# Attention, expert choice and mixture of experts in one kernel: packed loads with x first, biases as matrix products, and shorter tails at the norms

## What was changed

- The loads: x and the mask are one load, which comes first; the transposed context and Wk are the second; Wq with both gate weights the third; then Wv and the context. The biases and gains are one row of a zeroed tile, loaded once from ScalarE's queue. TensorE spreads them with a float32 product whose stationary tile is a row of ones over zeros; those products start the accumulation of the k and q projections (and of the logits of the last mixture). The bias of v is no longer added to v: GpSimd adds it, times its gain, to the tokens.
- k and q are cut into parts straight from PSUM. q is cut as four heads and twelve heads, in place of eight and eight; in both attentions only the first group of four is turned ahead of the list, the other three inside it at steps 1, 3 and 5 in place of idle products. The product for v moves partly, and its scaling wholly, into the start of attention 0.
- "O" of the first three groups comes at steps 18, 19 and 21 of the list. VectorE takes the sums of the norm by columns as each part of the tokens is ready.
- For the first choice of experts the tokens are centred only. The logits are scaled by 1/sigma inside the exponential, and the tokens by ScalarE afterwards, ahead of the gather.
- The last scatter goes to two banks of its own, one per tile, and the sum of the earlier three is added before it. Four of the fourteen high parts of the last mixture's weights are made by ScalarE after q of layer 1 in place of before it.

`high`, `rest_of` and `middle_low` are the three steps of the former `parts`: high part to bf16, the rest, middle and low parts.

```diff
+TURN_O = (18, 19, 21)
+TURN_Q = (1, 3, 5)
+WARM_START, WARM, WARM_ROUND = 9, 3, 3
...
-KEYS_BY = (("act", "dve", "act", "dve"), ("act", "act", "act", "act"))
+KEYS_BY = (("act", "dve", "act", "act"), ("act", "act", "act", "act"))
...
-TWO_HALVES = (slice(0, NH // 2), slice(NH // 2, NH))
+FIRST_REST = (slice(0, GH), slice(GH, NH))
...
                 ORDER.append(("A", n // GH, n % GH))
-                if 0 < n < LAG:
-                    ORDER.append(("W", 0, 0))
+                if n in TURN_Q:
+                    ORDER.append(("Q", 1 + TURN_Q.index(n), 0))
+                elif n < LAG:
+                    ORDER.append(("W", n, 0))
...
                 if h == 1 and g > 0:
                     ORDER.append(("V", g - 1, 0))
+                if n in TURN_O:
+                    ORDER.append(("O", TURN_O.index(n), 0))
             if n % GH == 0 and 0 < n <= NH:
                 ORDER.append(("M", n // GH - 1, 0))
-        ORDER += [("O", 0, 0), ("O", 1, 0), ("V", NG - 1, 0), ("O", 2, 0), ("O", 3, 0)]
+        ORDER += [("V", NG - 1, 0), ("O", 3, 0)]
...
         def _(sp):
-            sp.dma_start(ctxT_s[:], ctxT).then_inc(loaded["ctxT"], 16)
-            sp.dma_start(wk_s[:], wk).then_inc(loaded["wk"], 16)
-            sp.dma_start(xs[:], x).then_inc(loaded["x"], 16)
-            sp.dma_start(bk_s[:], bk.partition_broadcast(P)).then_inc(loaded["bk"], 16)
-            sp.dma_start(wq_s[:], wq).then_inc(loaded["wq"], 16)
-            sp.dma_start(maski[:], mask).then_inc(loaded["mask"], 16)
-            for dst, src in ((graw[:, 0:2], g_xattn), (graw[:, 2:4], g_ffn)):
-                sp.dma_start(dst, src.partition_broadcast(P)).then_inc(loaded["gains"], 16)
-            for dst, src in ((bq_s, bq), (bv_s, bv)):
-                sp.dma_start(dst[:], src.partition_broadcast(P)).then_inc(loaded["bias"], 16)
+            sp.dma_start(xm_s[:], xm).then_inc(loaded["xm"], 16)
+            sp.dma_start(ck_s[:], ck).then_inc(loaded["ck"], 16)
+            sp.dma_start(wqg_s[:], wqg).then_inc(loaded["wqg"], 16)
             sp.dma_start(wv_s[:], wv).then_inc(loaded["wv"], 16)
-            sp.dma_start(gw0[:], gate0).then_inc(loaded["gate0"], 16)
             sp.dma_start(ctx_s[:], ctx).then_inc(loaded["ctx"], 16)
...
-            pool.wait_ge(A[0]["q_lo"], len(TWO_HALVES))
+            pool.wait_ge(A[0]["q_lo"], len(FIRST_REST))
+            ready()
+            for i in range(2):
+                const(pool.affine_select(out=head_row[:], in_=head_row[:], compare_op=ALU.not_equal, fill=1.0,
+                                         base=-LOW * i, pattern=[[-1, GH], [0, P]], channel_multiplier=1))
+                ready()
+            assert done[0] == N_CONST, done[0]
+            pool.wait_ge(bv_ok, 1)
+            pool.wait_ge(xn_ok[0], TT)
+            pool.tensor_tensor(xs, xs, bcast(bv_tg, 1, TT), ALU.add).then_inc(xs_ok, 1)
+            pool.wait_ge(A[0]["m_ok"], NG)
...
-            act.wait_ge(loaded["gains"], 32)
-            act.activation(tg[:], graw[:], ACT.Tanh).then_inc(tg_ready, 1)
+            act.wait_ge(const_dve, N_VECS)
+            act.dma_start(vecs[0:1, :], vectors).then_inc(loaded["vecs"], 16)
+            act.wait_ge(tg_ps, 1)
+            act.activation(tg[:], bank(SPREAD)[:, 0:4], ACT.Tanh).then_inc(tg_ready, 1)
             turned_norm()
-            act.wait_ge(k32_ok, TT)
-            copies(0, "k", k32, rk, k_nat, K_PLACES, ALL_HEADS)
-            act.wait_ge(loaded["bias"], 32)
+            copies(0, "k", part(k_nat, K_PLACES[0], ALL_HEADS[0]), rk, k_nat, K_PLACES, ALL_HEADS)
+            take_k(0, TURN[0], 0)
+            q_hi = part(q_nat, Q_PLACES[0], ALL_HEADS[0])
+            copies(0, "q", q_hi, rq, q_nat, Q_PLACES, FIRST_REST[:1])
+            copies(0, "q", q_hi, rq, q_nat, Q_PLACES, FIRST_REST[1:], 1)
+            take_k(0, TURN[2], 2)
+            take_q(0, 1)
+            take_k(0, TURN[3], 3)
+            take_q(0, 2)
             act.wait_ge(tg_ready, 1)
-            act.activation(bv_s[:], bv_s[:], ACT.Copy, scale=tg[:, 0:1]).then_inc(bias_ok, 1)
-            take_k(0, TURN[:1])
-            act.wait_ge(A[0]["q32_ok"], TT)
-            copies(0, "q", q32, rq, q_nat, Q_PLACES, TWO_HALVES)
-            take_k(0, TURN, 1)
+            act.wait_ge(const_dve, N_DVE)
+            act.wait_ge(v_ps, TT)
+            act.activation(v_aug[0][:, :, :, 0:W], bank(VALUES_PS).rearrange("p (t h w) -> p t h w", t=TT, w=W), ACT.Copy, scale=tg[:, 0:1])\
+               .then_inc(v_ok, 1)
+            act.wait_ge(bv_ps, 1)
+            act.activation(bv_tg, bank(SCORE_K[0])[:, 0:D], ACT.Copy, scale=tg[:, 0:1]).then_inc(bv_ok, 1)
+            take_q(0, 3)
...
-            act.activation(lg[:], lg[:], ACT.Exp).then_inc(ex_ok, 1)
+            act.wait_ge(rs_ok[1], 1)
+            for t in range(TT):
+                act.activation(lg[:, t, :], lg[:, t, :], ACT.Exp, scale=rs[1][:, 1, t:t + 1]).then_inc(ex_ok, 1)
+            for t in range(TT):
+                act.activation(xn2[:, t, :], xn2[:, t, :], ACT.Copy, scale=rs[1][:, 1, t:t + 1]).then_inc(xn_ok[1], 1)
...
+            high_parts(0, NE1 + 2)
             act.wait_ge(A[1]["q32_ok"], TT)
             act.wait_ge(A[0]["qt_ps"], NG)
-            copies(1, "q", q32, rq, q_nat, Q_PLACES, TWO_HALVES)
+            copies(1, "q", q32, rq, q_nat, Q_PLACES, FIRST_REST)
+            for g in range(NG):
+                take_q(1, g)
+            high_parts(NE1 + 2, len(PIECES))
             attention(1)
...
+            def columns(i, part_no):
+                g0, n = OUT_PARTS[part_no]
+                dve.wait_ge(A[i // 2]["x_ok"], part_no + 1)
+                for t in range(TT):
+                    chain.add(dve.bn_stats(st[i][:, t, part_no, :], xs[:, t, GH * W * g0:GH * W * (g0 + n)]))
+            def gathered(i):
+                dve.wait_ge(dve_step, chain.n)
+                for t in range(TT):
+                    dve.bn_aggr(mv[i][:, t, :], st[i][:, t].rearrange("p a b -> p (a b)")).then_inc(mv_ok[i], 1)
             def norm(i, dst):
...
+            def first_queries(layer, src):
+                high(dve, layer, "q", src, q_nat, Q_PLACES, FIRST_REST[0])
+                rest_of(dve, layer, "q", src, rq, q_nat, Q_PLACES, 0, FIRST_REST[0])
+                middle_low(dve, chain, layer, "q", rq, q_nat, Q_PLACES, 0, FIRST_REST[0])
+                high(dve, layer, "q", src, q_nat, Q_PLACES, FIRST_REST[1])
+                take_q(layer, 0)
+                rest_of(dve, layer, "q", src, rq, q_nat, Q_PLACES, 1, FIRST_REST[1])
...
+                stats = 2 * layer + 1
+                take_o(0)
+                take_o(1)
                 add_output(*OUT_PARTS[0])
-                take_o(NG - 1)
-                for g0, n in OUT_PARTS[1:]:
-                    add_output(g0, n)
-                dve.wait_ge(a["x_ok"], len(OUT_PARTS))
+                take_o(2)
+                columns(stats, 0)
+                add_output(*OUT_PARTS[1])
+                take_o(3)
+                columns(stats, 1)
+                add_output(*OUT_PARTS[2])
+                columns(stats, 2)
+                gathered(stats)
...
-            dve.wait_ge(loaded["bk"], 16)
-            for t in range(TT):
-                dve.wait_ge(k_ps, t + 1)
-                dve.tensor_tensor(k32[:, :, t, :], heads(bank(SCORE_K[t])[:, 0:D]), heads(bk_s[:]), ALU.add).then_inc(k32_ok, 1)
-                if t == 0:
-                    norm(0, lambda t: xn[:, t, :])
-            dve.wait_ge(k32_ok, TT)
-            parts(dve, chain, 0, "k", k32, rk, k_nat, K_PLACES, ALL_HEADS)
-            def value(t):
-                dve.wait_ge(bias_ok, 1)
-                dve.wait_ge(v_ps, t + 1)
-                dve.scalar_tensor_tensor(out=v_aug[0][:, t, :, 0:W], in0=heads(bank(SCORE_K[t])[:, D:2 * D]), scalar=tg[:, 0:1],
-                                         in1=heads(bv_s[:]), op0=ALU.mult, op1=ALU.add).then_inc(v_ok, 1)
-            dve.wait_ge(loaded["bias"], 32)
-            for t in range(TT):
-                dve.wait_ge(q_ps, t + 1)
-                dve.tensor_tensor(q32[:, :, t, :], heads(bank(SCORE_Q[1 - t])[:, 0:D]), heads(bq_s[:]), ALU.add).then_inc(A[0]["q32_ok"], 1)
-            dve.wait_ge(A[0]["q32_ok"], TT)
-            parts(dve, chain, 0, "q", q32, rq, q_nat, Q_PLACES, TWO_HALVES)
-            for g in range(NG):
-                if KEYS_BY[0][g] == "dve":
-                    dve.wait_ge(A[0]["kt_ps"], g + 1)
-                    dve.tensor_copy(k_t[0][0:ROWS[0], GH * g:GH * (g + 1), :],
-                                    bank16(TURN[g])[0:ROWS[0], :].rearrange("p (h s) -> p h s", h=GH)).then_inc(A[0][f"kt_ok{g}"], 1)
-            take_q(0)
-            for t in range(TT):
-                value(t)
+            norm(0, lambda t: xn[:, t, :])
+            dve.wait_ge(k_ps, 1)
+            high(dve, 0, "k", projected(KEYS_PS), k_nat, K_PLACES, ALL_HEADS[0])
+            rest_of(dve, 0, "k", projected(KEYS_PS), rk, k_nat, K_PLACES, 0, ALL_HEADS[0])
```

(136 more changed lines are left out.)

222 lines of the change are left out of this document (110 added, 112 removed).

## The program it belongs to

```python
def layer0_attention(x, ctx, mask):            # x is the layer norm of the tokens
    q, k, v = heads(x @ Wq.T + bq), heads(ctx @ Wk.T + bk), heads(ctx @ Wv.T + bv)
    s = q @ k.T / 4 - 10000 * (1 - mask)
    return join(softmax(s) @ v)

def layer0_experts(x):                         # each expert chooses k = 64 tokens
    affinity = softmax(x @ gate_w.T).T
    gating, idx = top_k(affinity, 64)
    h = silu(x[idx] @ w_gate.T) * (x[idx] @ w_up.T)          # inner width 1024
    return zeros.at[idx].add(gating * (h @ w_down.T))

def layer1_attention(x, ctx):                  # causal, no projections
    s = where(causal, heads(x) @ heads(ctx).T / 4, -big)
    return join(softmax(s) @ heads(ctx))

def layer1_experts(x):                         # each token takes its 2 best of 8
    w = two_best(softmax(x @ w_gate + gate_bias))
    hid = swiglu(x @ w1_shared)
    return swiglu(x @ w_shared_in) @ w_shared_out + sum_e w[:, e] * (hid @ w2[e])

x = x + tanh(g_xattn[0]) * layer0_attention(layernorm(x), ctx, mask)
x = x + tanh(g_ffn[0])   * layer0_experts(layernorm(x))
x = x + tanh(g_xattn[1]) * layer1_attention(layernorm(x), ctx)
x = x + tanh(g_ffn[1])   * layer1_experts(layernorm(x))
```

## Baseline

| what | value |
|---|---|
| median of 3 runs | 178.66 us (178.64 to 196.81) |
| the profiled execution | 179.65 us, span 177.9 us (core 0, the slowest; the others 173.6 to 177.5) |
| busy share of the span | PE 89%, weight load 53%, VectorE 49%, ScalarE 36%, GpSimd 21% |
| chain that ended last | PE 67%, VectorE 20%, DMA 4%, ScalarE 3%, issue 3% |
| mean granted clock of TensorE | 0.971 on core 0, 1.000 on core 6 (span 173.6 us) |

### Profiler output for the unedited kernel

How to read it: one execution, slowest core, us unless ns; L and a number is a source line. 1 busy time by engine, 2 the same in 40 slices (tenths; PEclk the granted TensorE clock), 3 DMA queues, 4 the chain that set the end, 5 groups by cost and what they waited for, 6 DMA issues and landing times.

```text
span 177.9 us, 2886 instructions; the slowest of 8 cores (173.6 to 177.9 us)
## 1 busy us (share of the span) xinstructions
PE 157.9 (89%) x1126; PEld 94.1 (53%) x1127; DVE 87.1 (49%) x243; ACT 64.5 (36%) x110; POOL 36.5 (21%) x63
## 2 busy tenths in 40 slices
PE   7449969998759899999999999987999988899993
PEld 1338727645256335344444444551667773399882
DVE  0285998845549821202102102106798748355864
ACT  2045815676057002410220220399825451344000
POOL 7471770000200040000000000001499910100000
PEclk9988987999997999999999999999999999999999
DMA  5768999999860003999999999940000000000000
GB/s 134 163 157 332 337 311 348 354 306 344 263 232 9 0 0 125 295 289 330 328 357 317 350 328 372 321 194 0 2 2 4 0 4 0 0 0 0 4 29 29
DMA packets 5341, 31.01 MB, mean 174 GB/s; under 512 B 1360, under 2 KB 2000, under 8 KB 3152
## 3 DMA queue, kind: packets, MB, share of 16 engines
q1 hardware_dynamic: 5328, 30.83, 53.5%
HBM read 30.56 MB, written 0.26 MB: 173 GB/s over the span
## 4 chain that ended last, share of the span: by engine, by line
PE 67%; DVE 20%; DMA 4%; ACT 3%; issue 3%; POOL 1%; SPq 1%; POOLq 0%; DVEq 0%; ACTq 0%
PE ps L1021 15%; PE ps L1100 10%; PE ps L1045 8%; DMA bk_s<-in_bk 4%; PE ps L861 4%; PE ps L879 4%; PE ps L863 3%; PE ps L1032 3%; PE ps L1052 2%; PE ps L780 2%; PE ps L998 2%; PE ps L824 2%; DVE top L680 2%; PE ps L929 2%; PE ps L827 2%
## 5 line engine op out<-in xcount | busy, mean ns | idle before, releaser
L1021 PE MATMUL ps<-gu_s,k_t 128*64 128x512 f32 x128 | 30.5, 600 | 0.3 <-issue 0.3
L780 PE MATMUL ps<-zerosb 128*128 128x512 bf16 x87 | 25.8, 408 | 4.1 <-DVE zerosb L627 1.0
L456 ACT ACTIVATE probs<-ps 128x512 f32<-128x512 f32 (+1 forms) x32 | 17.2, 544 | 19.8 <-PE ps L865 10.0
L705 DVE TENSOR_TENSOR probs<-probs,ps 128x512 f32<-128x512 f32 x8 | 5.5, 689 | 34.2 <-PE ps L1021 32.7
L339 POOL TENSOR_SCALAR rs<-mv 128x2 f32<-128x2 f32 x4 | 0.8, 191 | 88.5 <-DVE mv L544 88.5
L861 PE MATMUL ps<-q_t,k_t 99*128 99x256 bf16 (+1 forms) x64 | 16.4, 270 | 0.8 <-DVE mT L592 0.7
L494 ACT ACTIVATE probs<-ps 128x512 f32<-128x512 f32 x8 | 4.8, 598 | 32.0 <-PE ps L1021 32.0
L780 PEld LDWEIGHTS ps<-zerosb 128*128 128x128 bf16 x87 | 7.8, 103 | 16.0 <-POOL rs L340 2.2
L863 PE MATMUL ps<-mT,head_row 128*128 128x256 bf16 x64 | 15.6, 267 | 0.0
L1045 PE MATMUL ps<-wd_s,probs 128*64 128x256 f32 x128 | 15.2, 381 | 0.0
L1021 PEld LDWEIGHTS ps<-gu_s,k_t 128*64 128x64 f32 x128 | 8.3, 136 | 12.4 <-issue 11.7
(11 more groups left out here) (210 smaller groups left out, 285.0 us busy)
## 6 DMA issues: line engine op xcount, KB each, us to landing
gu_s<-in_gate_up SPq DMA_DIRECT2D x8, 2048.0 KB, 17.3
wd_s<-in_down SPq DMA_DIRECT2D x8, 1024.0 KB, 17.9
w_s<-in_w SPq DMA_DIRECT2D x1, 2048.0 KB, 12.9
wsi_s<-in_ws_in SPq DMA_DIRECT2D x1, 512.0 KB, 9.2
w_s<-in_w1s SPq DMA_DIRECT2D x1, 512.0 KB, 9.9
ctxT_s<-in_ctxT SPq DMA_DIRECT2D x1, 256.0 KB, 3.1
wk_s<-in_wk SPq DMA_DIRECT2D x1, 256.0 KB, 3.9
xs<-in_x SPq DMA_DIRECT2D x1, 256.0 KB, 5.9
```

The costliest lines, as they stand in the source:

```text
L456: act.activation(probs[g % 2][:, h, 0:width], bank(SCORE_K[h % 2])[:, 0:width], ACT.Exp, scale=SCALE).then_inc(a["p_ok"], 1)
L780: pe.matmul(bank(b).rearrange("p (a b) -> p a b", a=4), zerosb[:], bcast(zerosb[:], 1, 4), start=True, stop=True, skip_group_check=True)
L1021: last = pe.matmul(bank(banks[j % 2])[64 * e:64 * e + 64, :], xin[:, d, 2 * pair + e, :], gu_s[j % GU_SLOTS][:, w, e, d, :], start=(d == 0 ...
```

## Forecast, written ahead of the run

TensorE paces the long middle; in five stretches it waits for a chain of other engines, which sets the end. Gains together 7.8 us, less about 1.3 us for moved products, net 6.5 us: 172.2 us, range 169.3 to 175.2.

## Timing with the edit

The edit cost 2.6% of the run time.

The changed kernel took 183.88 us (median of 4 runs, 181.83 to 184.12) against 178.72 us before: a ratio of 1.0256, 95% interval 1.0143 to 1.0370. The kernel is slower, clear of the noise, though the interval leaves open whether by more than 2%; 172.2 us had been forecast.

The account below looks back on a forecast made before the run.

Parts of the forecast that it names:

- the sign: Whole kernel: faster by over 2% at 0.87, within 2% at 0.11, slower by over 2% at 0.02.
- x first makes the first score come 4.3 us earlier: Start: xn ready before the keys are projected, q at the higher clock; first score from 20.83 to near 16.5 us.
- Of the 4.3 us about 2.7 us reach the first B: Attention 0, first list: VectorE's twelve heads and one k group between the maxima leave about 2.7 us of gain.
- End of attention 0: 2.0 us: Behind the last V: one output part left, shorter sums, power off the path; 2.2 us less 0.2 for a second exponential.
- End of the experts 0.7 us: Last scatter: the 0.70 us addition of both tiles and the sums behind it overlap the scatter, gaining 0.7 us.
- start of attention 1 0.5 us: Turning later q groups, 1.06 us for 16 pieces, leaves the path; VectorE's heads and weight parts leave 0.5 us.
- Four delayed weight parts take some back: Start of attention 1: ScalarE's parts precede the first exponential; with VectorE's twelve heads they leave 0.5 us, not sized alone.
- End of attention 1 1.9 us: Behind attention 1's last V: gain as in attention 0, but the power stays; 1.9 us.
- The moved products return about 1.3 us: Lists that TensorE paces: products moved inside them take back about 1.3 us of the 7.8 us gain.
- The way to the other side that the prediction named: Both attentions' starts: fewer idle products, longer lower clock, late exponentials; 179.7 us; slower by over 2% had chance 0.02.

Follow-up runs that it names:

- second profiled run: The changed kernel itself run again, unaltered, on another chip: 182.82 us, ratio 1.0246 (1.0187 to 1.0306) against the kernel before.

## Afterwards

### Why the prediction was wrong

With the changed kernel at 183.88 us against 178.72 before, and a forecast of 172.2, the sign was wrong. The main cause of the outcome: the work and waits that the change took out of the stretches between the attentions came back inside the two attentions, in the fixed order of TensorE's queue. From the first score to the last V they grew from 21.3 to 24.7 us (20.5 to 21.3 before, by core) and from 20.6 to 24.2 us, 7.0 us together, on the cores whose granted clock stayed up there, while the stretches around them gained 6.2 us and lost 0.8 us. Two placements carry most of the loss: with the one k copy on VectorE moved to where it is idle, the four weight parts on ScalarE put back ahead of q, and the bias products behind the keys (the repaired kernel), the time was 179.84 us, a ratio of 1.0069. With the keys also loaded first it was 179.54 us against 178.92 us before, a ratio of 1.0014 (0.9973 to 1.0054). The loss was gone, but the forecast gain did not come. The place of the bias products had no part in it: moved alone they left the time at 182.96 us.

Step by step:

- **x first makes the first score come 4.3 us earlier.** It came 2.8 us earlier on the median core (20.3 to 17.4 us), and on the slowest core of the profiled run at 18.9 us. The step that failed is that xn, once ready ahead of the keys, would be free to go. It was ready, at 6.6 to 7.0 us, but TensorE takes its queue in order, with the bias products and the keys ahead. The vectors of the bias products held TensorE idle for 0.9 to 2.2 us, and the keys' load, now second, landed at 6.3 to 7.3 us in place of 4.4 to 5.2 us. The keys started at 6.8 to 8.6 us in place of 4.5 to 5.3 us, and on half of the cores part of their eight passes ran at the pace of the lower clock (2.5 to 3.5 us in place of 1.97). The turned x started at 8.7 to 11.7 us against 9.2 to 10.8 us before: x landing 3 us earlier was worth nothing. The gain that remained came from the q projection at the upper clock and from one turned group in place of four. With the two loads swapped back in the repaired kernel, the average of the cores fell by another 1.5 us, the time by 0.3 us.
- **Of the 4.3 us about 2.7 us reach the first B, as VectorE has twelve heads and a k group between the maxima.** On the median core nothing reached it: 25.4 us in both kernels. VectorE's own work was counted, the wait it causes was not. The second group of q, turned at step 1 of the list into the PSUM bank of that k group, needs the k copy to be done, which VectorE does behind the second maximum; TensorE waited 1.8 us, and the third score, ready to go, stood behind it. First score to first B grew by 2.7 us. With the copy moved alone, 1.23 us of it were gone (7.92 to 6.69 us). The rest is close to the three turned groups of q that now sit in the list, about 0.45 us each; that they are the rest was not tested for this attention alone. Behind it stands the bias of v: the first B waits 0.5 us for ScalarE.
- **End of attention 0: 2.0 us.** The stretch behind the last V gave 1.60 us (4.95 to 3.35 us), the way to the first expert product took 0.29 us of it back. The mechanism was right; the O behind the last V now stands bare in the chain.
- **End of the experts 0.7 us, start of attention 1 0.5 us.** Up to the first score 1.32 us were gained, about the 1.2 us forecast for the two. Turning the later groups had been priced by one row of 16 pieces, 1.06 us, where three groups are 24 pieces. But from there to the first B 1.44 us were lost, as three turned groups of q, 0.45 us each, sit in the list. With all of q ahead of the list again in both attentions the time was 183.48 us, not to be told from the changed kernel's: in attention 1 the first score came 1.78 us later and the way to the first B was 1.44 us shorter, so the split is worth 0.3 us there. The gain of turning three groups later is nearly all given back in the list.
- **Four delayed weight parts take some back.** They were mis-sized. ScalarE's first exponential stood behind them, and TensorE waited 1.0 us; put back ahead of q, first B to last V of attention 1 fell from 18.38 to 17.23 us. These 1.15 us were in the sum only as part of a remainder.
- **End of attention 1 1.9 us.** It was 0.46 us behind the last V (4.97 to 4.51 us). Of attention 0's 1.60 us, 1.1 us are the power with its step and the waits around it (VectorE had waited 1.12 us for it before), which stay here. The sum had taken off only 0.3 us for them, though it had put the power at 0.73 us itself. With the weight parts ahead again the list still took 17.23 us, against 16.21 before; this last 1.0 us is put down to the O steps, of which TensorE's waits for VectorE are 1.2 us in place of 0.2. Moving the third O back behind the last V did not help: the list became 0.5 us shorter and the stretch behind it 1.1 us longer.
- **The moved products return about 1.3 us.** This is the step that failed most, a term that no row had been given for. With the 1.6 us for the first list (4.3 less 2.7) the sum had set about 2.9 us against the two lists, and they took 7.0 us. This and the start are the steps that turned the sign.
- The spread products ahead of the last gate logits were not in the sum: 0.45 us (3.25 to 3.70 us).
- The way to the other side that the prediction named, a thinner start of both attentions with more time at the lower clock and late exponentials, was priced at 179.7 us; slower by over 2% had a chance of 0.02. Late exponentials did happen (1.0 us in attention 1). The clock was not the main part: the stretches grew by 7.0 us at the upper clock, and the mean granted clock, which leaves out the time before its first rise, was 0.977 to 0.980 against 0.977 to 0.984.

That products start in program order is also what the Trainium skill says, in "PSUM — Partial Sum Buffer", section "Engine vs sequencer instructions": the loading of weights can overlap matmuls in flight, but matmuls start and complete in program order. The trace agrees: on the slowest core the turned x, ready at 7.0 us, waited until 11.65 us behind the keys.

What stays open: in the first profiled run the changed kernel is 1.6 us behind on the median core, in the timed runs 3.4 us on the average core and 4.3 to 5.2 us on the slowest. The clock carries part of that difference. In a second profiled run three cores took 8.5 to 9.1 us for the first list in place of 7.92 us at a granted clock of 0.80 to 0.81, and the median core was 2.5 us behind. The start, which differs by up to 5 us between cores (15.6 to 20.6 us), carries another part; why a given core is late was not isolated.

### What to carry to other kernels

When an engine follows one fixed list, a step moved into it costs its own time plus every wait that its inputs bring, and whatever stands behind it waits too; for each moved step, ask which copy on another engine it needs and whether that copy is done by then. Moving a load to the front is worth only what its consumer can use: look at what stands ahead of the consumer in its queue, and which load now lands later for it. Work moved off one engine's critical stretch should be followed to the next one that it delays, here four weight copies that stood ahead of the first exponential.

### What the runs showed of the hardware

A row of 3 KB, issued from ScalarE's queue at 1.84 us beside loads of 257 and 512 KB on SyncE's, took 5.11 us to land on core 6:
```profile
1.84 5.11 DMA vecs<-in_vectors
```
Its first reader started between 5.0 and 7.7 us from core to core. The Trainium skill, in "DMA: Bandwidth & Descriptors", section "Issuing engines are not separate DMA queues", says that loads issued by different engines end up on the same 16 DMA engines and interleave, and that issuing from several of them saves only the time of issuing. The trace is in line with it: the small load had a queue of its own and still landed after the 257 KB, which was read from 4.16 us on.

A granted clock of 1.00 at the start of a kernel need not mean the upper level. With the bias products behind the keys, core 1 took 3.60 us for eight passes that take 1.97 us at the upper level, at a granted clock of 1.00. Its first clock record starts at 10.3 us, and the time ahead of it is counted as full. In the changed kernel that record starts at 4.0 us on core 3, which did the eight passes in 1.97 us, and at 10.5 us on core 0, which took 2.93 us for them, from 8.54 us on. So at the start the length of a pass has to be read beside the clock.

The clock can cost as much as a repaired wait gains. In the repaired kernel, core 0, the granted clock fell at the start of attention 1 (windows; PEclk is the third column from the right), with TensorE busy 2.22 of the 3 us before, and first score to first B took 7.28 us in place of 5.80 us. In the first profiled run of the changed kernel no core showed this, in the second core 0 did (7.28 us at 0.77).
```profile
121.00:124.00 3.00, 2.22 (x22) 1.39 (x20) 2.29 (x8) 1.49 (x4) 0.00 (x0) 1.00 0.00 0
124.00:128.00 4.00, 2.83 (x26) 2.33 (x25) 2.77 (x9) 1.18 (x2) 2.70 (x3) 0.72 0.01 4
128.00:131.00 3.00, 3.00 (x32) 2.30 (x30) 2.15 (x8) 1.75 (x2) 3.00 (x3) 0.81 0.00 0
```
